# Attention scores on four row groups, and expert weights read once, in a fused cross-attention and mixture-of-experts layer

### What does this kernel compute?

```python
x = x + tanh(g_xattn[0]) * xattn(layernorm(x), ctx, ctx, Wq, bq, Wk, bk, Wv, bv, Wo, bo)
x = x + tanh(g_ffn[0]) * ffn(layernorm(x), Wg, W1, W2, W3)

def xattn(Q, K, V, ...):            # x (2, 1024, 256), ctx (2, 77, 256), 16 heads of 16
    q, k, v = split_heads(Q @ Wq + bq), split_heads(K @ Wk + bk), split_heads(V @ Wv + bv)
    attn = softmax(einsum('bhqd,bhkd->bhqk', q, k) / sqrt(16))
    return merge_heads(attn @ v) @ Wo + bo

def ffn(x, Wg, W1, W2, W3):         # 8 experts, D = 256, H = 512
    top_vals, top_idx = top_k(x @ Wg, 2)
    weights = the softmax of top_vals, at the places of top_idx (0 elsewhere)
    return sum(silu(x @ W1[e]) * (x @ W2[e]) @ W3[e] * weights[..., e] for e in range(8))
```

### What was edited?

The scores: each tile's 16 heads become eight matmuls, each over 32 rows (two heads) and 154 columns, on the four groups of 32 rows of the array, each group with a PSUM bank of its own. The weights are read once, as pieces; ScalarE rounds a piece into the high part, and VectorE (one piece of three) and GpSimd (two) subtract it. The residual sum x1 goes to a buffer with two places, and the normalised rows are written straight into the rows that are scattered, where they were computed twice. The transposes of o and of the next xn share one PSUM bank, one semaphore and one copy by ScalarE. The output projection goes to the end of TensorE's step, and VectorE's o, x1 and statistics to the end of its own; the logits are copied one step earlier. TensorE's attention loop is unrolled, and the routing of the first group of tiles begins at step 11 in place of 12.

```diff
-        bank = [... f"bank{i}", [P, 512] ... for i in range(6)]
-        score_banks = ... [P, 2, 512]
+        bank = [... f"bank{i}", [P, 512] ... for i in range(4)]
+        score_banks = ... [P, GROUPS_OF_ROWS, 512]
-        x_sb = x1 = rows[:, :, 0:D]
+        x_sb = rows[:, :, 0:D]
+        x1_kept = sb("x1_kept", [P, 2, D])
-    BEHIND_MAX = {12: [("top", 0, 0)], 13: [("slots", 0, 0)], 15: [("tables", 0, 0)]}
+    BEHIND_MAX = {11: [("top", 0, 0)], 13: [("slots", 0, 0)], 15: [("tables", 0, 0)]}
 # TensorE, attention_step
-                    for m, h0, h1 in ((0, 0, 6), (0, 6, 8), (1, 8, 12), (1, 12, 16)):
-                        target = scores_last if h0 // BANK_HEADS == 2 else score_banks[:, h0 // BANK_HEADS, :]
-                        ins = pe.matmul(target[:, at:at + (h1 - h0) * KEYS], qT[:, m, :],
-                                        kblock[:, parity, m, h0 - half0:h1 - half0, :]...
+                    for m in range(DK):
+                        for g in range(GROUPS_OF_ROWS):
+                            row, at = g * ROWS, m * PAIR * KEYS
+                            ins = pe.matmul(score_banks[:, g, at:at + PAIR * KEYS], qT[row:row + ROWS, m, :],
+                                            kblock[row:row + ROWS, parity, m, :, :]...
...
+                transpose_group(t, other, 1)
                     for k in range(DK):
-                        ins = pe.transpose(bank_o[:, k * P:(k + 1) * P], o_sb[:, k * P:(k + 1) * P], ident[:, :])
-                    ins.then_inc(oT_in_psum, 1)
+                        ins = pe.transpose(oT_psum[:, k * P:(k + 1) * P], o_sb[:, k * P:(k + 1) * P], ident[:, :])
                 if middle(t, 0, TT - 1):
-                    transpose_xn(t + 1, other)
+                    ins = transpose_xn(t + 1, other)
+                if middle(t, 0, TT + 2):
+                    ins.then_inc(oxT_in_psum, 1)
                 values(t, other, 0, 4)
                 transpose_group(t, other, 2)
+                values(t, other, 4, 8)
+                if middle(t, 3, TT + 3):
+                    transpose_rows(t, other)
                 if middle(t, 0, TT - 1):
                     project_q(t + 1, other)
...
 # ScalarE, attention_step
+                if middle(t, 1, TT + 1):
+                    evacuate_group(t, other, 0)
+                    evacuate_group(t, other, 1)
+                if middle(t, *SPLIT):
+                    round_weights(t, pair - 1, parity, 1)
+                if middle(t, 0, TT + 2):
+                    evacuate_oxT(...)
+                if middle(t, 1, TT + 1):
+                    evacuate_group(t, other, 2)
+                if middle(t, *SPLIT):
+                    round_weights(t, pair - 1, parity, 2)
...
                 if middle(t, 0, TT):
                     act.wait_ge(shifted_ready, t + 1)
                     act.activation(shifted, shifted, ACT.Exp, scale=SQ).then_inc(probs_ready, 1)
+                if middle(t, SPLIT[0] - 1, SPLIT[1] - 1):
+                    round_weights(t + 1, pair - 1 + parity, other, 0)
+            def round_weights(t, index, parity, k):
+                act.wait_ge(w_piece_loaded[k], (t - SPLIT[0] + 1) * 16)
+                act.copy(wh_sb[:, bass.ds(index, 1), 3 * parity + k, :], w_piece[:, k, :].unsqueeze(1)).then_inc(w_high_ready[k], 1)
 # GpSimd
-            def load_high(e):
...
-            def keep_rows(t):
...
+                pool.tensor_scalar(rows[:, t, 0:D], x1_kept[:, p, :], mv2[:, p, 0:1], rstd2[:, p:p + 1],
+                                   ALU.subtract, ALU.mult).then_inc(xg_ready, 1)
             def split_low(t):
-                e, at = (t - SPLIT[0]) // 2, t % 2 * 3 + 2
+                e = (t - SPLIT[0]) // 2
+                for k in (1, 2):
+                    at = t % 2 * 3 + k
+                    pool.wait_ge(w_high_ready[k], t - SPLIT[0] + 1)
...
```

More of the change, by code:

```diff
@@ L59, in flamingo_layer @@
     TT = T // P
-    HEADS_HALF = P // HD
+    ROWS = 32
+    PAIR = ROWS // HD
+    GROUPS_OF_ROWS = P // ROWS
+    GROUP_HEADS = HEADS // GROUPS_OF_ROWS
     FLAT = HEADS * KEYS
@@ L92, in flamingo_layer @@
     AHEAD.insert(AHEAD.index(("A", TT + 1)) + 1, ("A", TT + 2))
-    BEHIND_MAX = {12: [("top", 0, 0)], 13: [("slots", 0, 0)], 15: [("tables", 0, 0)]}
-    BEHIND_SUB = {12: [("top", 0, 1)], 13: [("slots", 0, 1), ("weights", 0)], 15: [("tables", 0, 1)], 16: [("tables", 0, 2)]}
+    BEHIND_MAX = {11: [("top", 0, 0)], 13: [("slots", 0, 0)], 15: [("tables", 0, 0)]}
+    BEHIND_SUB = {11: [("top", 0, 1)], 13: [("slots", 0, 1), ("weights", 0)], 15: [("tables", 0, 1)], 16: [("tables", 0, 2)]}
     SCATTERS = {13: (0, 1), 14: (0, 2), 15: (0, 1), 16: (1, 2), 17: (1, 0)}
@@ L115, in sem @@
             return stack.enter_context(nc.semaphore(name))
-        bank = [stack.enter_context(nc.psum_tensor(f"bank{i}", [P, 512], F32)) for i in range(6)]
-        score_banks = stack.enter_context(nc.psum_tensor("score_banks", [P, 2, 512], F32))
+        bank = [stack.enter_context(nc.psum_tensor(f"bank{i}", [P, 512], F32)) for i in range(4)]
+        score_banks = stack.enter_context(nc.psum_tensor("score_banks", [P, GROUPS_OF_ROWS, 512], F32))
         ident = sb("ident", [P, P])
@@ L185, in flamingo_layer @@
         xn, o_sb = small_area[:, 0:D], small_area[:, D:2 * D]
-        xnT, qT, oT = (small_area[:, a * D:(a + 1) * D].rearrange("p (k n) -> p k n", k=DK) for a in range(2, 5))
+        oT_xnT = small_area[:, 2 * D:4 * D]
+        oT, xnT, qT = (small_area[:, a * D:(a + 1) * D].rearrange("p (k n) -> p k n", k=DK) for a in range(2, 5))
         negmax = sb("negmax", [P, 2, HEADS])
@@ L232, in flamingo_layer @@
         weighted_area = low_area[:, E * low_words:]
+        marks_before_last = low_area[:, E * low_words + kblock_words:]
+        assert E * TT + READY[0] * (2 * E - 1) <= marks_words and COLS * (NV - 1) <= kblock_words
         assert max(E * TT, COLS * NV) <= (PCH + DK) * P - 2 * D
@@ L295, in flamingo_layer @@
         st2_ready = sem("st2_ready")
-        w_high_loaded = sem("w_high_loaded")
+        w_high_ready = [sem(f"w_high_ready{k}") for k in range(3)]
         w_piece_loaded = [sem(f"w_piece_loaded{k}") for k in range(3)]
@@ L498, in add_rows @@
                     in_=y_sb[j % 2], in_offset=None, compute_op=ALU.add).then_inc(y_added, 16)
[L500 to L514 removed]
+            def split_low(t):
+                e = (t - SPLIT[0]) // 2
+                for k in (1, 2):
+                    at = t % 2 * 3 + k
+                    pool.wait_ge(w_high_ready[k], t - SPLIT[0] + 1)
+                    pool.tensor_tensor(wl_sb[:, e, at, :], w_piece[:, k, :], wh_sb[:, e, at, :].bitcast(F32),
+                                       ALU.subtract).then_inc(w_low_ready[k], 1)
             pool.wait_ge(stats1_ready, 1)
@@ L566, in _ @@
                             residual(t + 1)
[L568 to L573, removed]
                         if t + 2 < TT:
@@ L615, in store_x1 @@
                 row = t % B * S + t // B * P
-                sp.dma_start(acc[row:row + P, :], x1[:, t, :]).then_inc(acc_written, 16)
+                sp.dma_start(acc[row:row + P, :], x1_kept[:, t % 2, :]).then_inc(acc_written, 16)
             for step in range(*SPLIT):
@@ L681, in _, with evacuate_oxT @@
             act.copy(ctxT[:, :, :], bank[0][:, 0:DK * B * KEYS].rearrange("p (k n) -> p k n", k=DK)).then_inc(ctxT_ready, 1)
-            def evacuate_xnT(t, parity):
-                act.wait_ge(xnT_in_psum, t + 1)
-                act.copy(xnT.rearrange("p k n -> p (k n)"), bank_x[:, 0:D]).then_inc(xnT_ready, 1)
+            def evacuate_oxT(t, first, last):
+                act.wait_ge(oxT_in_psum, t + 2)
+                act.copy(oT_xnT[:, first * D:last * D], bank_x[:, first * D:last * D]).then_inc(oxT_ready, 1)
+            def round_weights(t, index, parity, k):
+                act.wait_ge(w_piece_loaded[k], (t - SPLIT[0] + 1) * 16)
+                act.copy(wh_sb[:, bass.ds(index, 1), 3 * parity + k, :], w_piece[:, k, :].unsqueeze(1)).then_inc(w_high_ready[k], 1)
             def bias_q(t):
@@ L694, in attention_step @@
                 other = 1 - parity
[L695 to L704, removed]
-                        c0, c1 = 4 * g if of_probs else PCH, 4 * g + 4 if g < 2 or rows_too else PCH
-                        act.wait_ge(probsT_in_psum, chunk_groups(t, g))
-                        act.copy(probsT[:, c0:c1, :].rearrange("p k n -> p (k n)"),
-                                 bank_p[(3 * other + g) % 2][:, (c0 - 4 * g) * P:(c1 - 4 * g) * P]).then_inc(probsT_ready, 1)
+                if middle(t, 1, TT + 1):
[4 more added lines that the diff above has]
+                if middle(t, 0, TT + 2):
+                    evacuate_oxT(t, 0 if middle(t, 2, TT + 2) else 1, 2 if middle(t, 0, TT - 1) else 1)
+                if middle(t, 1, TT + 1):
[3 more added lines that the diff above has]
+                if middle(t, 3, TT + 3):
+                    act.wait_ge(xgT_in_psum, t - 2)
```

(164 more changed lines are left out.)

127 lines of the change are left out of this document (46 added, 81 removed).

### What did one profiled run look like?

The page is one execution under the profiler, slowest core; times in us unless marked ns, Lnnn a source line. Parts: engine busy times, 40 slices in busy tenths (PEclk is TensorE's granted clock), DMA queues, the critical chain, the costliest instruction groups (busy, mean ns, idle before and its releaser), DMA issues.

```text
span 400.2 us, 8025 instructions
## 1 busy us (share of the span) xinstructions
PE 350.3 (88%) x2174; PEld 262.5 (66%) x2195; DVE 221.0 (55%) x589; ACT 147.9 (37%) x296; POOL 199.4 (50%) x284
## 2 busy tenths in 40 slices
PE   3799999999997987968899669999999999999940
PEld 3588889888886876844566446666666666666630
DVE  1876776767779777544768404444444444444420
ACT  1135455454444443222533214333433344334410
POOL 7836658568474678862177732333333333333330
PEclk9999999999998898557999959999999999999995
DMA  6915577583856465452257433333333333333226
GB/s 192 369 29 158 151 242 222 164 248 94 260 165 188 159 187 160 158 160 67 40 123 185 122 66 51 59 53 56 55 62 54 53 53 53 53 53 53 40 29 220
DMA packets 38819, 49.06 MB, mean 123 GB/s; under 512 B 4614, under 2 KB 29549, under 8 KB 38765
## 3 DMA queue, kind: packets, MB, share of 16 engines
q0 software_dynamic: 15728, 21.96, 25.6%
q1 hardware_dynamic: 22709, 26.75, 22.0%
q10 hardware_dynamic: 360, 0.08, 0.1%
HBM read 35.98 MB, written 14.90 MB: 127 GB/s over the span
## 4 chain that ended last, share of the span: by engine, by line
PE 53%; DMA 14%; POOL 12%; issue 7%; DVE 7%; SPq 3%; ACT 1%; POOLq 0%; DVEq 0%; ACTq 0%
PE score_banks L943 8%; PE score_banks L949 7%; PE score_banks L945 7%; POOL sorted_rows L487 7%; DMA wh_sb<-in_L_ffn_W_dram 4%; PE bank L943 4%; PE bank L945 4%; PE bank L949 4%; PE bank L918 3%; PE bank L968 3%; DMA accumulator<-probsT,ids 3%; PE score_banks L836 3%; PE bank L932 2%; DMA w_piece<-in_L_ffn_W_dram 2%; PE bank L801 2%
## 5 line engine op out<-in xcount | busy, mean ns | idle before, releaser
L496 POOL DMA_INDIRECT accumulator<-probsT,ids x39 | 61.0, 1565 | 123.2 <-ACT probsT L742 116.1
L1319 DVE TENSOR_TENSOR small_area<-bank,hTh 128x512 bf16<-128x512 f32 x39 | 27.0, 691 | 83.8 <-ACT hTh L733 83.8
L943 PE MATMUL score_banks<-wh_sb,xTh 128*128 x156 | 57.1, 448 | 1.3 <-DVE small_area L1307 1.2
L707 ACT COPY probsT<-bank 128x512 f32<-128x512 f32 (+1 forms) x50 | 28.7, 575 | 67.8 <-PE bank L901 51.7
L949 PE MATMUL score_banks<-wh_sb,small_area 128*128 x156 | 48.9, 394 | 0.0
L945 PE MATMUL score_banks<-low_area,xTh 128*128 x136 | 43.6, 390 | 1.6 <-issue 0.2
L918 PEld LDWEIGHTS bank<-vblock,probsT 128*128 128x128 f32 x320 | 43.5, 203 | 1.9 <-issue 0.3
L918 PE MATMUL bank<-vblock,probsT 128*128 128x34 f32 (+1 forms) x320 | 43.2, 278 | 0.1
L487 POOL DMA_INDIRECT sorted_rows<-rows,slot x32 | 33.1, 1035 | 12.9 <-issue 8.4
L742 ACT ACTIVATE probsT<-bank,weight 128x256 f32<-128x256 f32 x39 | 18.5, 475 | 53.9 <-DMA accumulator<-probsT,ids 21.2
L730 ACT ACTIVATE wqo_sb<-score_banks 128x512 f32<-128x512 f32 x39 | 23.4, 599 | 31.9 <-PE score_banks L949 31.8
(11 more groups left out here) (170 smaller groups left out, 653.0 us busy)
## 6 DMA issues: line engine op xcount, KB each, us to landing
w_piece<-in_L_ffn_W_dram SPq DMA_DIRECT2D x48, 256.0 KB, 3.8
wh_sb<-in_L_ffn_W_dram POOLq DMA_DIRECT2D x24, 512.0 KB, 5.7
probs<-sorted_rows SPq DMA_DIRECT2D x39, 130.0 KB, 2.1
accumulator<-rows SPq DMA_DIRECT2D x16, 128.0 KB, 1.9
rows<-in_x_dram SPq DMA_DIRECT2D x2, 896.0 KB, 8.0
sorted_rows<-w_piece SPq DMA_DIRECT2D x9, 130.0 KB
accumulator<-probsT,ids POOLq DMA_INDIRECT x39, 3.8
sorted_rows<-rows,slot POOLq DMA_INDIRECT x32, 3.6
```

The costliest lines, as they stand in the source:

```text
L496: pool.indirect_dma_start(out=acc, out_offset=bass.IndirectOffsetOnAxis(ap=ids[:, j:j + 1].bitcast(U32), axis=0), in_=y_sb[j % 2], in_offs ...
L707: act.copy(probsT[:, c0:c1, :].rearrange("p k n -> p (k n)"), bank_p[(3 * other + g) % 2][:, (c0 - 4 * g) * P:(c1 - 4 * g) * P]).then_inc( ...
L943: pe.matmul(psum, high[:, k, :], wh_sb[:, bass.ds(e, 1), c, n:n + width], start=k == 0, stop=False)
L1319: dve.tensor_tensor(hTl.rearrange("p k n -> p (k n)"), hT_psum, hTh.rearrange("p k n -> p (k n)").bitcast(F32), ALU.subtract).then_inc(hTl ...
```

### How long did it take before?

| | us |
|---|---|
| median of 3 runs | 408.88 |
| lowest, highest | 401.01, 411.77 |
| the profiled execution | 401.95 |
| its span | 400.2 |
| busy: PE, PEld, DVE | 350.3, 262.5, 221.0 |
| busy: ACT, POOL | 147.9, 199.4 |

### What happened to the run time?

The edit cost 13.6% of the run time.

| | us |
|---|---|
| median of 4 runs after | 456.91 (454.16 to 464.16) |
| median of 4 runs before | 405.46 (401.01 to 411.77) |
| ratio, 95% interval | 1.136 (1.127 to 1.145) |
| the profiled execution, its span | 464.16, 462.4 |

What follows compares the result with a forecast made beforehand. TensorE was taken to bound the attention steps, with ScalarE next: 8.7 us steps become about 7.7, 13 us over some 13 steps, plus perhaps 4 us of stall, 17 us off 408.9; 393 us predicted, between 378 and 407.

Steps and rivals of the forecast that it cites:

- TensorE sets the pace, and the scores fall from 2.2 to 0.6 to 1.0 us: First-half attention steps: TensorE, busy 29.32 of 30 us, limits; scores on four row groups save it 1.2 to 1.6 us a step.
- The second reading of the weights is gone, and with it a stall of perhaps 4 us: Attention's chain of waits: dropping the second weight reading, whose landing took 8.43 us at 99.64, saves perhaps 4 us.
- Three roundings of 592 ns make ScalarE the next limit, at 7.7 us a step: Attention steps: roundings add 1.8 us to ScalarE, whose loop of 6.1 to 6.3 us holds steps at about 7.7, not 7.1.
- 17 us faster in all: Whole kernel: 13 us from one us over some 13 attention steps, plus perhaps 4 us from a stall on the weights.
- The strongest way to the other side: Attention steps: late weight pieces hold ScalarE's copies and TensorE up, clock falls; about 9.5 us a step, near 419 us; slower 0.13.
- Behind the attention little changes: Behind step 13, GpSimd's scatters and the experts set the end; little change there, no size given.

### Why was the prediction wrong?

The main cause of the 13.6% is a ring of waits through four engines that the change closed once a step. VectorE's x1, at the end of the step, releases SyncE's store; the weight pieces stand behind that store in SyncE's queue and leave late; ScalarE waits for them in front of a rounding, with the copies that TensorE needs behind it; TensorE stands idle for up to 3.1 us a step (21.1 us in 10 waits from 40 to 180 us), its clock falls to 0.61 to 0.77 from 60 to 180 us, and its output projection ends the step that gives the next x1. Steps grew from 9.0 to 13.1 us, 61 us over 15 steps, of a span that grew by 62. With nothing moved but the store, from ahead of the three weight pieces to behind them, the kernel took 394.8 us, faster than the 404.0 us of the kernel before.

Some 11 of the 61 us are not the ring's. The scores of the fourth tile began at 50.5 us against 39.3 before, ahead of the first store of x1 (51.2 us), with the clock at 0.50 and TensorE busy 29.41 of 30 us from 20 to 50 us. In the profiled run with the store moved they began at 40.6 us, with a clock of 1.00 from 30 to 60 us, although up to 30 us the two kernels have the same work. Why the clock stayed down is open, and so is whether it did in the runs that were not profiled.

- *TensorE sets the pace, and the scores fall from 2.2 to 0.6 to 1.0 us.* Right of the scores: 0.74 us for the eight matmuls over 32 rows each, at the full clock. But the pace was set by the ring, not by TensorE. The Trainium skill, "TensorE: Matmul & The Clock Gate", Part 3, "Packing small matmuls — row/col tiling", tells that matmuls on distinct groups of rows run side by side and gives 3.07 times for four of them with 512 columns; the trace comes near it, with 2.18 / 0.74 = 2.9 times, though against four matmuls over 128 rows with mostly more columns.
- *The second reading of the weights is gone, and with it a stall of perhaps 4 us.* DMA traffic fell from 49.06 to 36.52 MB, but no stall went with it. The landing of 8.43 us at 99.64 us, from which the 4 us were taken, held TensorE up for nothing: it was busy 15.00 of 15 us from 95 to 110 us, at the full clock. In the changed kernel the landing that mattered was that of a weight piece, ahead of ScalarE's copies: ScalarE waited 48.7 us for it in 10 waits from 40 to 180 us.
- *Three roundings of 592 ns make ScalarE the next limit, at 7.7 us a step.* The roundings took 622 ns. That they make a limit was wrong: with the store moved, ScalarE was busy 22.75 us and TensorE 29.90 from 60 to 90 us, and a steady step took 7.3 us on TensorE's work alone.
- *17 us faster in all.* This is the step that failed. The sum counted ScalarE's work and not what it waits for, and took each weight piece to be there when its rounding came up. But SyncE takes its queue in order, and the store of x1 stood ahead of the pieces. So the steps, 9.0 us before, grew to 13.1 us in place of falling to 7.7. In the kernel before the store stood there too, x1 came about as late in a step (at 64.02 and 72.42 us, with scores from 64.6 and 72.9), and SyncE waited for it just so (us in total from 40 to 150 us, times, longest):

  ```profile
  SPq L616 <- DVE rows L1145: 64.6, 12, 11.1
  ```

  But there the pieces were read by VectorE and GpSimd, and no copy of ScalarE stood behind them. With the store behind the pieces 9 of the 17 us were there.
- *The strongest way to the other side: ScalarE stands before a piece that has not landed, the copies hold TensorE up, the clock falls; 9.5 us a step, 419 us, at 0.13.* The mechanism came true, but was given too small a chance, and its size was missed: 13.1 us a step and 456.9 us. The ring was not traced to its end, so that the waiting x1 and the store were left out, and the fall of the clock on top was too small. With the wait filled by matmuls that nobody reads, 2.66 us a step, the kernel took 433.1 us in place of 456.9, at a clock of 0.83 to 1.00, 8.0% above the kernel before in place of 13.6%. Filling a gap shortens no wait, so these two fifths of the loss were the clock's. The Trainium skill, "TensorE: Matmul & The Clock Gate", section "HAM oscillation — how this bites in real kernels", describes a kernel that waits for DMA in each turn of its loop and falls back to the halved clock in each; the ring's turns agree, with a granted clock that goes between its two levels, 1.2 and 2.4 GHz, and is 0.61 to 0.77 of the full one in the mean from 60 to 180 us. The stretch from 20 to 50 us, at 1.2 GHz with TensorE busy nearly all the time, does not come from such waits.
- *Behind the attention little changes.* Right: 218.4 us before, 217.2 after, from the first expert product to the end.

Two more runs bear the ring out. With the three roundings moved behind the copies of probabilities and the store left ahead of the pieces, the kernel took 407.4 us; with the store behind the first piece only, 416.6 us. Each shortens the ring without opening it. With the store behind all three pieces some later steps are longer than 7.3 us; in the first of them, 10.1 us, GpSimd takes the low part of a piece only behind two normalisations, frees the piece's buffer late, and the next piece lands late ahead of a rounding. Not tried was a cure for that, nor what the row groups alone are worth without the rest of the change.

### What carries over to other kernels?

When an engine that feeds the critical one is given a new input by DMA, follow that input back through the queue that issues it: a store that waits for the end of a step, issued ahead of the loads, makes the loads wait for the end of the step too. Put loads ahead of stores in a queue that takes them in order, or waits that may be late behind the copies that others need. And count an idle gap in TensorE with the clock that it costs in the work that follows, not as the wait alone.

### What had not been expected of the hardware

- Some two fifths of the loss were the clock's. Matmuls that nobody reads, in the place of the wait, made the changed kernel 24 us faster (456.9 to 433.1 us).
- GpSimd's normalisation of 128x256 elements took 558 ns with multiply and add, and 1234 ns after the change, with subtract and multiply (medians of 16 each). In the changed kernel it cost nothing visible, GpSimd being idle for half of the stretch from 60 to 90 us. With the store moved, two of them (1.24 and 1.21 us) stand in the chain that makes a later weight piece late. Which part of the new form is slow was not separated.
